# A third chunk's front partly under the scan, two fronts moved 2 to 4 steps, earlier sends, a reordered tail, and 3 weight tiles ahead of the slot tiles

## The edit

In the scan, the fronts of chunks 0 and 1 take fewer steps (choice at 14 to 17 instead of 16 to 20, slots at 19 and 20 instead of 22 to 24, gates at 23 instead of 27), and chunk 2 gets the same placement, as far as the 64 steps reach: its addition, statistics, scaling, transposition, logits and the first two parts of its choice. Sends start at step 39 instead of 43. Behind the scan the rest of the front is put in a new order on all engines. In the second expert phase SyncE issues 3 weight tiles before it waits for the sends, and then a slot tile and the weight tile three further on in turn; before, all 8 came first.

```diff
@@ -47,6 +47,7 @@
 NORM_DVE = (2, 1, 1)
 STEPS = STATES * NCH
 EARLY = 2
+W_AHEAD = (SLOTS, 3)
 Z_STEP = 8
 POOL_STEPS = (18, 20, 22, 29, 31)
 DVE_STEPS = STEPS - len(POOL_STEPS)
@@ -406,12 +407,15 @@
                     sp.dma_start(slot_x[:, r, :], slots_dram[bass.ds(first, P), :]).then_inc(slot_in[r], 16)
                     if not known(k) or k:
                         weights(i, r, first)
+                    elif r + W_AHEAD[ph] < SLOTS:
+                        weights(i + W_AHEAD[ph], r + W_AHEAD[ph], value(r + W_AHEAD[ph]))
 
 
                 sp.wait_ge(plan_ok, ph + 1)
-                for r, first in enumerate(first_slots(0, SLOTS)):
-                    weights(r, r, first)
-                in_order(sp, load, first_slots)
+                firsts = first_slots(0, SLOTS)
+                for r in range(W_AHEAD[ph]):
+                    weights(r, r, firsts[r])
+                in_order(sp, load, lambda k, n: firsts if known(k) and k == 0 else first_slots(k, n))
 
                 for r in range(SLOTS):
                     sp.wait_ge(stored[r], 16 * uses(r) * (ph + 1))
@@ -555,14 +559,14 @@
                         add_ln((n + 3) // 4)
                     if c == 0 and n in (3, 7, 11):
                         times_u((n + 1) // 4)
-                    if c in (1, 2) and n == 9:
+                    if c and n == 9:
                         inverse_deviation(2, c - 1)
-                    if c == 2 and n in (11, 13, 15):
-                        send(1, 0, (n - 11) // 2)
-                    if c == 3 and n in (1, 3, 5, 7, 9):
-                        send(1, 0, 3 + n // 2)
-                    if c == 3 and n in (11, 13, 15):
-                        send(1, 1, (n - 11) // 2)
+                    if c == 2 and n in (7, 9, 11, 13, 15):
+                        send(1, 0, (n - 7) // 2)
+                    if c == 3 and n in (1, 3, 5):
+                        send(1, 0, 5 + n // 2)
+                    if c == 3 and n in (7, 9, 11, 13, 15):
+                        send(1, 1, (n - 7) // 2)
 
                 def drives(s):
                     j, c = POOL_STEPS.index(s), s // STATES
@@ -583,16 +587,14 @@
                     pool.tensor_tensor(seen[:, s % 4, :], state[:, n, :], c_sb[:, s % 4, :], ALU.mult).then_inc(seen_ok, 1)
 
                 scan_steps(read_out)
-                inverse_deviation(2, 2)
-                send(1, 1, 3)
-                send(1, 1, 4)
-                send(1, 1, 5)
-                send(1, 1, 6)
-                inverse_deviation(2, 3)
-                send(1, 1, 7)
-                for q in (2, 3):
-                    for j in range(TOPK * TPC):
-                        send(1, q, j)
+                for j in range(5, TOPK * TPC):
+                    send(1, 1, j)
+                for j in range(TOPK * TPC):
+                    if j == 2:
+                        inverse_deviation(2, 3)
+                    send(1, 2, j)
+                for j in range(TOPK * TPC):
+                    send(1, 3, j)
 
             for q in range(NCH):
                 inverse_deviation(0, q)
@@ -824,15 +826,15 @@
                     nc.scalar.activation(h_pre[:, q, k, :], bank[PRE_BANK][:, :], ACT.Copy).then_inc(pre_ok, 1)
 
                 def late(q, at):
+                    if at == 13:
+                        apply(2, q)
                     if at == 14:
-                        apply(2, q)
-                    if at == 16:
                         turn(2, q)
-                    if at == 17:
+                    if at == 15:
                         second_rows(1, q)
-                    if at == 20:
+                    if at == 18:
                         tangent(1, q)
-                    if at == 27:
+                    if at == 23:
                         slots_and_gates(1, q)
                     if 28 <= at < 28 + KH:
                         copy_pre(q, at - 28)
@@ -842,7 +844,7 @@
                         rest_of_z()
                     if c and n == 4:
                         copy_y(c - 1)
-                    for q in range(EARLY):
+                    for q in range(EARLY + 1):
                         late(q, s - STATES * (q + 1))
                     if s == 0:
                         act.wait_ge(max_ok, 3)
@@ -863,16 +865,14 @@
                 act.preload_act_table_set("gelu_apprx_tanh_and_others")
                 act.wait_ge(seen_ok, STEPS - STATES + 2 * KH)
                 shared_pre(0, (0, 1))
+                tangent(1, 2)
                 copy_y(3)
-                shared_pre(0, (2, 3))
-                apply(2, 2)
+                shared_pre(0, (2,))
+                slots_and_gates(1, 2)
+                shared_pre(0, (3,))
                 shared_pre(1, (0,))
-                turn(2, 2)
+                apply(2, 3)
                 shared_pre(1, (1,))
-                second_rows(1, 2)
-                tangent(1, 2)
-                apply(2, 3)
-                slots_and_gates(1, 2)
                 turn(2, 3)
                 shared_pre(1, (2, 3))
                 second_rows(1, 3)
@@ -1194,22 +1194,18 @@
                         gathered(2, q)
                     if at == 10:
                         scale(2, q)
+                    if at == 14:
+                        choose(q, (0,))
+                    if at == 15:
+                        choose(q, (1,))
                     if at == 16:
-                        choose(q, (0,))
+                        choose(q, (2, 3))
                     if at == 17:
-                        choose(q, (1,))
-                    if at == 18:
-                        choose(q, (2,))
+                        choose(q, (4,))
                     if at == 19:
-                        choose(q, (3,))
+                        place(q, (0,))
                     if at == 20:
-                        choose(q, (4,))
-                    if at == 22:
-                        place(q, (0,))
-                    if at == 23:
-                        place(q, (1,))
-                    if at == 24:
-                        place(q, (2,))
+                        place(q, (1, 2))
 
                 def scan(c, n, s):
                     if s + 1 < STEPS and s + 1 not in POOL_STEPS:
@@ -1235,15 +1231,12 @@
                 drives(0)
                 dve.wait_ge(exp_ok, NCH)
                 scan_steps(scan)
-                add_mamba(2)
-                sums(2, 2)
+                choose(2, (2, 3, 4))
+                place(2)
                 half_bias(1, 0)
-                scale(2, 2)
                 add_mamba(3)
                 sums(2, 3)
-                choose(2)
                 scale(2, 3)
-                place(2)
                 choose(3)
                 place(3)
                 make_plan(1)
@@ -1536,11 +1529,11 @@
                                      xT[:, LEFT + q * CH:LEFT + (q + 1) * CH], start=True, stop=True).then_inc(pre_ps, 1)
 
                 def late(q, at):
+                    if at == 12:
+                        turn(2, q)
                     if at == 14:
-                        turn(2, q)
-                    if at == 16:
                         route(1, q)
-                    if at == 22:
+                    if at == 19:
                         ranks(1, q)
                     if 26 <= at < 26 + KH:
                         fc_pre(q, at - 26)
@@ -1566,21 +1559,18 @@
                 pe.wait_ge(driven, DVE_STEPS)
                 add_state(STEPS - 2)
                 add_state(STEPS - 1)
+                ranks(1, 2)
                 output(3)
                 pe.wait_ge(scanned, STEPS)
-                turn(2, 2)
-                shared_proj(1, 0, (0,))
-                route(1, 2)
-                shared_proj(1, 0, (1,))
-                ranks(1, 2)
-                shared_proj(1, 0, (2,))
+                shared_proj(1, 0)
+                shared_fc(1, 2, (0,))
                 turn(2, 3)
-                shared_proj(1, 0, (3,))
+                shared_fc(1, 2, (1,))
                 route(1, 3)
-                shared_proj(1, 1, (0,))
+                shared_proj(1, 1, (0, 1))
                 ranks(1, 3)
-                shared_proj(1, 1, (1, 2, 3))
-                shared_fc(1, 2)
+                shared_proj(1, 1, (2, 3))
+                shared_fc(1, 2, (2, 3))
                 shared_fc(1, 3)
                 shared_proj(1, 2)
                 shared_proj(1, 3)
```

## The program it belongs to

```python
x = x + 0.5 * ffn(layernorm(x))
x = x + mamba(layernorm(x))
x = x + 0.5 * ffn(layernorm(x))

# ffn, with 8 experts, TOP_K = 2, HIDDEN = 512
shared = gelu(xf @ Wfc_s + bfc_s) @ Wproj_s + bproj_s
topk_p, topk_i = top_k(softmax(xf @ Wr), TOP_K)
topk_p = topk_p / sum(topk_p)
for e in range(8):
    h = gelu(xf @ Wfc[e] + bfc[e]) @ Wproj[e] + bproj[e]
    routed = routed + h * gate[:, e:e + 1]
return shared + routed

# mamba, with 128 inner channels and 16 states
x, z = split(transpose(hidden @ W_in))
x = gelu(conv4(x)); z = gelu(conv4(z))
dt, Bm, Cm = split(x @ W_xproj)
delta = softplus(dt @ W_dt + b_dt)
h[l] = exp(delta * A) * h[l-1] + delta * Bm * x     # a scan over l = 0..2047
y = sum_n(h * Cm) + x * D
return concat(y, z) @ W_out
```

## Where the time went without the edit

| what | value |
|---|---|
| time, median of 3 runs | 452.88 us (452.83 to 453.36) |
| the profiled execution's own time | 453.1 us |
| its span | 451.3 us |
| mean granted TensorE clock | 0.943 of full speed |
| TensorE busy | 361.1 us (80%) |
| VectorE busy | 279.8 us (62%) |
| ScalarE busy | 225.5 us (50%) |
| GpSimd busy | 262.7 us (58%) |
| row sends (`slots<-rows`, line 508) | 64 x 996 ns = 63.7 us |
| scan instruction (line 1226) | 64 x 1256 ns = 79.9 us |
| read-out (line 583) | 64 x 1277 ns = 80.6 us |

### Its profile

One profiled execution on the slowest core, in us unless ns is written; L12 is line 12 of the kernel. 1 busy time (PEld: TensorE's weight loads), 2 busy tenths in 40 slices (PEclk: granted clock), 3 DMA queues, 4 the chain that ended last, 5 costly groups with the idle time before them and its releaser, 6 DMA issues. The chain is left out here.

```text
span 451.3 us, 8267 instructions
## 1 busy us (share of the span) xinstructions
PE 361.1 (80%) x2186; PEld 260.0 (58%) x2187; DVE 279.8 (62%) x778; ACT 225.5 (50%) x555; POOL 262.7 (58%) x275
## 2 busy tenths in 40 slices
PE   2899949999995089956787979888689699899950
PEld 1737739999995033312242433433576599899940
DVE  5558104444443669799999999999664144344424
ACT  3444516656664166977344436436543266456520
POOL 6577724545544330469987768999866043555540
PEclk9999959999999579999997999999999899999985
DMA  7613722776770500186799894665025546767708
GB/s 233 210 52 100 241 68 69 202 202 198 185 218 31 186 0 12 25 139 143 192 159 158 171 143 119 153 153 126 30 67 149 170 121 170 212 180 196 208 17 276
DMA packets 48017, 64.16 MB, mean 142 GB/s; under 512 B 7362, under 2 KB 24536, under 8 KB 47984
## 3 DMA queue, kind: packets, MB, share of 16 engines
q1 hardware_dynamic: 43296, 55.30, 49.9%
q0 software_dynamic: 4544, 8.47, 5.3%
q10 hardware_dynamic: 144, 0.00, 0.0%
HBM read 52.91 MB, written 11.75 MB: 143 GB/s over the span
## 5 line engine op out<-in xcount | busy, mean ns | idle before, releaser
L524 POOL DMA_INDIRECT back<-slot_y,slot_x x78 | 76.7, 983 | 97.7 <-DVE slot_y L1067 80.2
L703 ACT ACTIVATE place<-bank,place 128x128 f32<-128x128 f32 x312 | 89.3, 369 | 87.5 <-PE bank L1394 87.5
L583 POOL TENSOR_TENSOR place<-place 128x512 f32<-128x512 f32 x64 | 80.6, 1277 | 17.1 <-DVE place L1226 15.0
L1513 PE MATMUL bank<-place,ident 128*128 128x512 f32 x128 | 72.6, 651 | 18.5 <-POOL place L583 18.0
L1409 PE MATMUL bank<-wproj,place 128*128 x624 | 84.0, 278 | 1.9 <-ACT place L703 1.7
L1394 PE MATMUL bank<-place 128*128 128x128 f32 x624 | 85.2, 282 | 0.2 <-DVE place L1055 0.2
L1226 DVE TENSOR_TENSOR_SCAN place<-bank,place 128x512 f32<-128x512 f32 x64 | 79.9, 1256 | 0.4 <-ACT bank L859 0.4
L1394 PEld LDWEIGHTS bank<-place 128*128 128x128 f32 x624 | 78.6, 198 | 0.8 <-DVE place L1055 0.8
L1409 PEld LDWEIGHTS bank<-wproj,place 128*128 128x128 f32 x624 | 76.2, 193 | 3.7 <-issue 3.5
L508 POOL DMA_INDIRECT slots<-rows,slot x64 | 63.7, 996 | 23.1 <-issue 17.1
L859 ACT ACTIVATE bank<-back_sb,a_neg 128x512 f32<-128x512 f32 x64 | 43.7, 687 | 41.8 <-DVE place L1226 41.5
(11 more groups left out here) (151 smaller groups left out, 408.4 us busy)
## 6 DMA issues: line engine op xcount, KB each, us to landing
place<-in_L_ffn_Wfc_b_dram SPq DMA_DIRECT2D x78, 258.0 KB
place<-bc_rows_dram SPq DMA_DIRECT2D x64, 256.0 KB, 3.9
slot_x<-slots SPq DMA_DIRECT2D x78, 65.0 KB
back_sb<-back SPq DMA_DIRECT2D x8, 512.0 KB, 5.4
b_sb<-bc_rows_dram SPq DMA_DIRECT2D x5, 256.0 KB, 3.9
back<-slot_y,slot_x POOLq DMA_INDIRECT x78, 3.3
slots<-pad_rows SPq DMA_DIRECT2D x16, 65.0 KB, 2.0
xres<-_attn_hidden_states_dram SPq DMA_DIRECT2D x4, 256.0 KB, 4.1
```

What stands on the lines that cost most here:

```text
L524: pool.indirect_dma_start(out=back_dram[:, :], out_offset=bass.IndirectOffsetOnAxis(ap=slot_x[:, r, ID:ID + 1].bitcast(I32), axis=0), in_= ...
L583: pool.tensor_tensor(seen[:, s % 4, :], state[:, n, :], c_sb[:, s % 4, :], ALU.mult).then_inc(seen_ok, 1)
L703: ins = nc.scalar.activation(slot_h[:, r % NEAR, h, :], bank[FC_BANK[r % NEAR]][:, h * P:(h + 1) * P], ACT.Gelu_apprx_tanh, bias=slot_w[:, ...
L1513: nc.tensor.matmul(bank[SUM_BANK[c % 2]][:, :], ident[:, :], seen[:, s % 4, :], start=False, stop=(n == STATES - 1)).then_inc(summed, 1)
```

## Expected

The scan and its hand-over through GpSimd's sends to the second expert phase were taken to bound the kernel: 452.9 - 2.3 (tail) - 1.0 (landing) + 0.9 (slot tile behind weights) = 450.5 us, range 448.5 to 452.4.

## Measured

Slower: a run takes 1.4% more time than it did.

The changed kernel takes 459.43 us (median of 4 runs, 457.76 to 462.45) against 452.97 us for the kernel before in the same comparison: ratio 1.0142, 95% interval 1.0109 to 1.0176. It is 1.4% slower. The forecast was 450.5 us, within 448.5 to 452.4. The profiled executions, 453.1 us before and 459.0 us after (spans 451.3 and 457.2 us), carry the difference and are compared here. In the later comparisons the executions of every kernel, the one before too, lie some 4 to 7 us apart, and in the traces the stretch ahead of the scan, which no edit touches, takes 193.5 to 196.6 us; so the scan is always counted from its first instruction.

The account below looks back on a forecast made before the run.

Parts of the forecast that it names:

- the 2.1 us: End of GpSimd's last scan read-out: put 2.1 us later, at 319.6, from added sends and VectorE work.
- the tail: From last read-out to last send: chunk 3's slots decide, sends from 336.6, last at 345.5 against 347.77, 2.3 us gained.
- VectorE's lead: In the scan: VectorE ended 1.8 us ahead of GpSimd, set against about 3 us of added VectorE work.
- The 3 us for chunk 2's own work: VectorE inside the scan: about 3 us more, 0.65 of it for chunk 2's addition, statistics, scaling and first choice.
- The landing: Last send's landing before the second expert phase: three weight tiles ahead instead of eight take about 1 us from 4.99.
- The interleaving of slot tiles and weight tiles: Second expert phase's start: slot tile 1 now stands behind weight tile 3, giving back about 1 us, 0.9 in the sum.
- The start's gain: Second expert phase: TensorE runs its tiles without notable gaps, so what the start gains, the end gains.
- The strongest way to slower: Chunk-2 hand-offs stall the scan's last ten steps another 3 us, interleaved weights starve first tiles 1 us: 454.2; slower 0.10.

Follow-up runs that it names:

- the run with both edits: Changed kernel with the sends of steps 41 and 57 one step later and the expert choice's conversion and comparison in separate steps; 452.47 us, ratio 1.0009.

## Looking back

### Why the prediction was wrong

The main cause of the slowdown: small VectorE instructions with two operands in SBUF are held off while GpSimd runs a read-out, and the change moved them, and the sends between the read-outs, so that five of them meet read-outs inside the scan. They cost 8.9 us in the changed kernel's trace (the 128x4 shift 2.79 us twice instead of 0.13 and about 0.14, the 128x32 comparison 1.40 twice instead of 0.26, the product with the ranks 1.53 instead of 0.26). Moving two sends by one step and taking two small parts of the choice apart, with everything else of the change in place, made the five short, the scan 8.3 us shorter (123.13 us instead of 131.45), and the kernel as fast as before (452.47 against 451.66 us, ratio 1.0009, 0.997 to 1.0048, where the change had 1.0142).

By the Trainium skill, page "SBUF — State Buffer", section "Who interferes with whom", a VectorE instruction with two SBUF inputs contends with a GpSimd instruction that reads SBUF, and whichever issues first blocks the other. The traces agree: a 128x4 multiply took 790 ns (median of 31) with both operands in SBUF, and 153 ns with one in PSUM, at the same places of the scan. Which instruction comes first is less plain in them: in the changed kernel the shift at 275.48 starts 0.27 us ahead of the read-outs at 275.75, and ends only with the second of them.

Step by step:

- The prediction let the read-outs of the scan end 2.1 us later, from GpSimd's count of sends and about 3 us of added VectorE work. This is the step that failed. They ended 9.8 us later (327.25 against 317.46), and 10.9 us later counted from the first scan instruction, which came 1.15 us earlier. VectorE's added instructions were counted at their free durations, and no term asked what GpSimd does while they run. GpSimd's waits for VectorE's scan grew from 15.0 to 23.3 us. With the fronts shortened and the sends early, but nothing of chunk 2 in the scan, the scan was still 7.7 us longer than before, and the kernel took 461.88 us.
- Even without the collisions the 2.1 us were too few. With the sends and the choice moved as above the read-outs ended 3.7 us later than before, counted from the first scan instruction (126.53 us against 122.80), and the tail gives back 4.0 us (27.3 us instead of 31.3). So the change without its collisions gains next to nothing, where 0.5% was forecast.
- VectorE's lead was read as slack: before, it ended its scan 1.8 us ahead of the start of GpSimd's last read-out. A two-operand instruction that runs behind a busy GpSimd has no such slack, since it waits for the very engine that is behind.
- The 3 us for chunk 2's own work were about right: 2.8 us is left when the 8.9 us are taken out, and the scan of the run with both edits is 3.3 us longer than before, 2.2 us of it in the steps that hold chunk 2's work.
- The tail was right: 27.3 us from the last read-out to the end of the last send, where the prediction's own times give 26.9 (345.5 plus one send, from 319.6), and chunk 3's slots decided, with a wait of 1.74 us, where the prediction's times give 1.7. Without chunk 2 under the scan the tail was 31.5 us.
- The landing was nearly right: 3.71 us for the last send instead of 4.99, a gain of 1.3 where 1.0 was expected. The interleaving of slot tiles and weight tiles was to cost 0.9 us, so that 0.1 us was left; from the last send's end to the first product the changed kernel needs 6.5 us, before 7.4, a gain of 0.9. But the comparison with the kernel before hides what issuing only 3 weight tiles first is worth. With all 8 first and the rest of the change the kernel took 463.24 us (ratio 1.0252 against 1.0142), and the first product came 9.0 us after the last send's end: SyncE began to issue the weight tiles 0.6 us ahead of that end, and 3.1 us ahead of it in the kernel before. The start's gain didn't reach the end whole: the last wait, for the expert results read back, took 7.75 us instead of 6.96, and why stays open.
- The strongest way to slower named stalled hand-offs in the last ten steps and a starved start, for 454.2 us. It had the direction right and the mechanism wrong: one of the five collisions lies in the last ten steps and three lie ahead of step 50, and the start was not starved.

### What to carry to other kernels

Where an instruction of one engine can be held off by those of another, as here, its cost depends on what the other engine runs at that moment. Before moving one, read from both timelines what stands beside it now and what will stand beside it then. In a pipelined loop, put an instruction with two SBUF operands directly behind the instruction that releases the other engine, or beside an operation that doesn't hold it off, or read one operand from PSUM. Summing added work is a lower bound only; a move that adds nothing can cost as much. And transfers that are issued ahead of a wait should take no longer to issue than the wait lasts, or they delay what stands behind it.

### What was not expected of the hardware

- The hold can last longer than one instruction. The shift waited from 313.13 to 315.92, through the end of a send and two read-outs that followed each other with no gap, 1.25 us each. Before, a shift that started at 275.53 between two read-outs took 0.13 us. Why the shift at 313.13 did not get in between its two read-outs stays open.
- Instructions of other forms are long beside GpSimd's too, so two operands in SBUF are not the only case: the 128x8 conversion after the scan, with one operand, took 1.69 us in the changed kernel (from 325.60; the last read-out ended at 327.25), 0.14 us at 253.83. The 128x128 scaling took 1.38 us in the kernel before beside a GpSimd multiply (from 242.87, the multiply from 242.88 to 244.16), 0.33 us at 275.59.
- A send (1.0 us) does not hold off such an instruction for its length: in the kernel before, two products with the ranks took 0.26 us from 300.50, within a send from 300.26 to 301.27. But the shift at 275.48 and the conversion at 325.60 both began inside a send and got through neither in the rest of it nor ahead of the next read-out. What sets them apart wasn't tried.
- TensorE's clock at the experts' start hung on little. Before, after 4.26 us of idle time, the first 16 products took 3.23 us at a granted clock of 0.67 (mean from 356 to 360 us). In the changed kernel, after gaps of 0.85 and 1.07 us, they took 1.95 us at 1.00, the 2.4 GHz level. With gaps of 0.85 and 1.00 us in the run with the sends one step later they took 3.58 us, at 0.65 from 360 to 364 us. The higher clock was worth almost nothing there: the products behind the 16 began 3.4 us after the first of them before, 3.5 us in the changed kernel and 3.5 us in the run with the sends later, because at the higher clock TensorE then waited 0.79 us for a slot tile and 0.44 us for ScalarE.
